# Ten tables by one-hot matmul, 32-column Gram matmuls and wide copies in a recommender tower

## What was changed

Tables 6, 10 and 11 join the one-hot lookup over all samples, so ten tables are looked up that way and sixteen are gathered, in four groups of four a tile; the half-width table goes. Nine groups of gathered rows are transposed during the one-hot stage. The copy of a group into XT walks the four slots innermost. The Gram product is one matmul a sample, 32 weights' columns by 28 moving columns, written to the 32 PSUM partitions of the sample's place in its group of four; a tile fills two banks. The blocks then lie together, and are copied with 16 copies a tile (the last tile in two halves of 16). The stages have a new order.

```diff
-ONEHOT = [5, 9, 21, 22, 2, 3, 4]
-PARTLY, PARTLY_FROM = 6, 2
-GATHERED = [f for f in range(N_TABLES) if f not in ONEHOT + [PARTLY]] + [PARTLY]
+ONEHOT = [5, 9, 21, 22, 2, 3, 4, 6, 10, 11]
+GATHERED = [f for f in range(N_TABLES) if f not in ONEHOT]
+AHEAD = 9
...
-    return [(0, SIDE - QUADS), (SIDE - QUADS, SIDE)] if t == LAST else [(0, SIDE)]
+    return [(0, QUADS), (QUADS, SIDE)] if t == LAST else [(0, SIDE)]
...
+SCHEDULE = (
+    "weights1 gram0.0 weights2 rows2.1 weights3 parts0.0 gram1.0 one0 relu0 "
+    "rows2.2 parts1.0 hidden0 one1 relu1 bias0 two0 rows2.3 gram2.0 "
+    "parts2.0 rows3.0 hidden1 bias1 two1 one2 relu2 rows3.1 hidden2 bias2 two2 rows3.2 rows3.3 "
+    "gram3.0 gram3.1 parts3.0 parts3.1 one3 relu3 one4 relu4 hidden3 bias3 hidden4 two3"
+)
...
-        if 1 <= i <= len(GROUPS):
-            steps += [("rows", 0, i - 1), ("out", "rows", 0, i - 1)]
+        if 1 <= i <= AHEAD:
+            at = divmod(i - 1, len(GROUPS))
+            steps += [("rows", *at), ("out", "rows", *at)]
...
-            return (XT[:, t, :, s:s + k].rearrange("d p s -> d s p"),
-                    src[:, 0:k * P].rearrange("d (s p) -> d s p", s=k))
+            return XT[:, t, :, s:s + k], src[:, 0:k * P].rearrange("d (s p) -> d p s", s=k)
...
-            t, s0 = BATCHES[batch]
-            bank, n = gram_bank(batch), rows_of(j)
-            src = psum[32 * i:32 * i + n, bank:bank + 2, :].rearrange("p b (q c) -> p (b q) c", q=4)
-            src = src[:, :, COLS * i:COLS * (i + 1)].rearrange("p q (m x) -> p x m q", x=4)[:, j, :, :]
-            dst = Z[32 * j:32 * j + n, t % 2, :, :].rearrange("p m (i q) -> p i m q", i=4)
-            return dst[:, i, :, s0 // 4:s0 // 4 + QUADS], src
+            q0, q1 = part_pieces(t)[x]
+            bank, n, halves = gram_bank(t) + q0 // QUADS, rows_of(j), (q1 - q0) // QUADS
+            src = psum[32 * i:32 * i + n, bank:bank + halves, 0:QUADS * COLS]
+            src = src.rearrange("p b (q m x) -> p x m b q", m=SOURCES, x=4)[:, j, :, :, :]
+            dst = Z[32 * j:32 * j + n, t % 2, :, SIDE * i + q0:SIDE * i + q1]
+            return dst.rearrange("p m (b q) -> p m b q", b=halves), src
...
-                    for q in range(QUADS):
-                        quad = XT[:, t, s0 + 4 * q:s0 + 4 * q + 4, :]
-                        last = nc.tensor.matmul(psum[:, bank + q // 4, q % 4 * P:q % 4 * P + 4 * COLS],
-                                                quad, quad[:, :, 0:COLS], start=True, stop=True)
+                    for q in range(q0, q1):
+                        for i in range(4):
+                            sample, at = XT[:, t, 4 * q + i, :], q % QUADS * COLS
+                            last = nc.tensor.matmul(psum[32 * i:32 * i + 32, bank + q // QUADS, at:at + COLS],
+                                                    sample, sample[:, 0:COLS], start=True, stop=True)
```

More of the change, by code:

```diff
@@ L44 @@
 SPREAD = 112
-ONEHOT = [5, 9, 21, 22, 2, 3, 4]
-PARTLY, PARTLY_FROM = 6, 2
-GATHERED = [f for f in range(N_TABLES) if f not in ONEHOT + [PARTLY]] + [PARTLY]
+ONEHOT = [5, 9, 21, 22, 2, 3, 4, 6, 10, 11]
+GATHERED = [f for f in range(N_TABLES) if f not in ONEHOT]
 SLOT_DENSE = 26
-SLOTS_ONEHOT = [24, 25, 19, 20, 21, 22, 23]
+SLOTS_ONEHOT = [24, 25, 16, 17, 18, 19, 20, 21, 22, 23]
 SLOTS_GATHERED = [s for s in range(F) if s not in SLOTS_ONEHOT + [SLOT_DENSE]]
@@ L56 @@
 GROUP = 4
-GROUPS = [list(range(g, min(g + GROUP, len(GATHERED)))) for g in range(0, len(GATHERED), GROUP)]
-def group(t, g):
-    return [k for k in GROUPS[g] if t < PARTLY_FROM or GATHERED[k] != PARTLY]
+GROUPS = [list(range(g, g + GROUP)) for g in range(0, len(GATHERED), GROUP)]
+AHEAD = 9
 BIAS_ROW = P - 1
@@ L69 @@
 LAST = TILES - 1
-BATCH = 32
-BATCHES = [(t, s) for t in range(TILES) for s in range(0, P, BATCH)]
 SIDE = P // 4
-QUADS = BATCH // 4
+QUADS = SIDE // 2
 I_ACT, I_DVE = (0, 1), (2, 3)
@@ L151, in order @@
         steps += [("out", "onehot", i)]
-        if 1 <= i <= len(GROUPS):
-            steps += [("rows", 0, i - 1), ("out", "rows", 0, i - 1)]
[L154 to L177, removed]
+        if 1 <= i <= AHEAD:
+            at = divmod(i - 1, len(GROUPS))
+            steps += [("rows", *at), ("out", "rows", *at)]
+    for word in SCHEDULE.split():
+        name = word.rstrip("0123456789.")
+        at = [int(x) for x in word[len(name):].split(".")]
+        steps += [(name, *at)]
+        if name == "gram":
+            steps += [("pairs", *at)]
+        elif name in ("rows", "hidden"):
+            steps += [("out", name, *at)]
     return steps
@@ L185, in tower @@
     n_onehot = len(ONEHOT)
-    rows_per_part = [tables[f].shape[0] // PART for f in ONEHOT + [PARTLY]]
+    rows_per_part = [tables[f].shape[0] // PART for f in ONEHOT]
     max_rows = max(rows_per_part)
@@ L236, in tower @@
         ps1 = [psum[:, 6, :]] * LAST
-        ps1 += [gram[:, 2 + half, 0:H1 // 2] for half in range(2)]
+        ps1 += [gram[:, half, 0:H1 // 2] for half in range(2)]
         ps2 = psum[:, 7, 0:H2]
@@ L278, in tower @@
         stored = sem("stored")
-        banks = [("dense",)] + [s for s in order() if s[0] in ("rows", "hidden") or s == ("onehot", n_onehot)]
+        banks = [("dense",)] + [s for s in order() if s[0] in ("rows", "hidden")]
         copied = [s[1:] for s in order() if s[0] == "out"]
-        blocks = [(i, c) for i in range(n_onehot + 1) for c in range(rows_per_part[i])]
+        blocks = [(i, c) for i in range(n_onehot) for c in range(rows_per_part[i])]
         dve_blocks = [b for b in blocks if not by_act(rows_per_part[b[0]], b[1])]
         act_blocks = [b for b in blocks if by_act(rows_per_part[b[0]], b[1])]
[L291 to L298, removed]
         def written(bank):
-            if bank[0] == "onehot" and bank[1] < n_onehot:
+            if bank[0] == "onehot":
                 return onehot_used, sum(rows_per_part[:bank[1] + 1])
@@ L310, in bank_to_XT @@
         def bank_to_XT(bank):
-            if bank == ("onehot", n_onehot):
-                src = featT[:, banks.index(bank) % 2, 0:(TILES - PARTLY_FROM) * P]
-                return (XT[:, PARTLY_FROM:TILES, :, SLOTS_GATHERED[-1]], src.rearrange("d (t p) -> d t p", p=P))
             if bank[0] == "onehot":
@@ L321, in bank_to_XT, with gram_bank, pairs_done, pair_block @@
             _, t, g = bank
-            k = len(group(t, g))
+            k = GROUP
             s = SLOTS_GATHERED[GROUPS[g][0]]
-            return (XT[:, t, :, s:s + k].rearrange("d p s -> d s p"),
-                    src[:, 0:k * P].rearrange("d (s p) -> d s p", s=k))
+            return XT[:, t, :, s:s + k], src[:, 0:k * P].rearrange("d (s p) -> d p s", s=k)
         def repeats_of(bank):
             slot = SLOT_DENSE if bank[0] == "dense" else None
-            if bank[0] == "onehot" and bank[1] < n_onehot:
+            if bank[0] == "onehot":
                 slot = SLOTS_ONEHOT[bank[1]]
             return [(XT[:, :, :, s], bank_to_XT(bank)[1]) for s in REPEATS.get(slot, [])]
-        def gram_bank(batch):
-            return 4 if batch == len(BATCHES) - 2 else 0 if batch == len(BATCHES) - 1 else 2 * (batch % 2)
-        def pair_block(batch, i, j):
-            t, s0 = BATCHES[batch]
-            bank, n = gram_bank(batch), rows_of(j)
-            src = psum[32 * i:32 * i + n, bank:bank + 2, :].rearrange("p b (q c) -> p (b q) c", q=4)
-            src = src[:, :, COLS * i:COLS * (i + 1)].rearrange("p q (m x) -> p x m q", x=4)[:, j, :, :]
-            dst = Z[32 * j:32 * j + n, t % 2, :, :].rearrange("p m (i q) -> p i m q", i=4)
-            return dst[:, i, :, s0 // 4:s0 // 4 + QUADS], src
+        def gram_bank(t):
+            return 2 * (t % 2)
+        def pairs_done(t, x):
+            return PAIR_COPIES * (PARTS_UP_TO[t] + x + 1)
+        def pair_block(t, x, i, j):
+            q0, q1 = part_pieces(t)[x]
[4 more added lines that the diff above has]
+            return dst.rearrange("p m (b q) -> p m b q", b=halves), src
         def by_side(tile):
@@ L377, in load_table @@
                     sp.wait_ge(lo_ready, i - 1)
-                src = tables[(ONEHOT + [PARTLY])[i]].rearrange("(p r) d -> p r d", r=r)
+                src = tables[ONEHOT[i]].rearrange("(p r) d -> p r d", r=r)
                 for first, end in ((0, SPREAD), (SPREAD, PART)):
@@ L401, in _ @@
             sp.dma_start(w1_raw[:, :, :], w1_pairs).then_inc(w1_loaded, 16)
-            load_ids(n_onehot)
-            load_table(n_onehot)
             sp.wait_ge(y_ready, TILES)
@@ L415, in _ @@
                         pool.wait_ge(*written(("rows", t - 2, g)))
-                    for k in group(t, g):
+                    for k in GROUPS[g]:
                         f = GATHERED[k]
@@ L446, in _ @@
                             act.wait_ge(onehot_ready_act, n)
-                        nc.scalar.activation(block(distance, i), ids_of(i), ACT.Abs,
+                        nc.scalar.activation(distance[0:PART, :], onehot_ids[i % 3][0:PART, :], ACT.Abs,
```

(63 more changed lines are left out.)

## What the kernel has to compute

```python
combined = jnp.concatenate([dense[:, None, :], e], axis=1)
inter = jnp.einsum('bfd,bgd->bfg', combined, combined)[:, TRIU_I, TRIU_J]   # 351 pairs
h = jnp.concatenate([dense, inter, dense], axis=1)
h = jnp.maximum(h @ W_top1 + b_top1, 0.0)     # 607 -> 512
h = jnp.maximum(h @ W_top2 + b_top2, 0.0)     # 512 -> 256
y = h @ W_top3                                # 256 -> 1
```

## Baseline

| | |
|---|---|
| time, median of 3 runs | 130.34 us (130.14 to 131.72) |
| the profiled execution | 131.73 us, span in the trace 129.9 us |
| TensorE matmul busy | 105.5 us, 618 instructions |
| VectorE / ScalarE / GpSimd busy | 78.9 / 88.4 / 78.5 us |
| mean granted TensorE clock | 0.974 |

### One profiled run, no edit

How to read it: one execution, slowest core, us unless ns; L and a number is a source line. 1 busy time by engine, 2 the same in 40 slices (tenths; PEclk the granted TensorE clock), 3 DMA queues, 4 the chain that set the end, 5 groups by cost and what they waited for, 6 DMA issues and landing times. The chain is left out here.

```text
span 129.9 us, 2056 instructions
## 1 busy us (share of the span) xinstructions
PE 105.5 (81%) x618; PEld 88.4 (68%) x618; DVE 78.9 (61%) x232; ACT 88.4 (68%) x210; POOL 78.5 (60%) x78
## 2 busy tenths in 40 slices
PE   6929983959989896877689999728999898896691
PEld 6917862738668576777577899515899668885670
DVE  5189529768969660757489995670047831878502
ACT  3057599999999973999989599553058944973130
POOL 1778877887878887877778878777778600000000
PEclk9996899999999999999999999997799999999999
DMA  1799999969899612211212112112212100000000
GB/s 52 228 254 311 268 357 259 262 172 228 247 268 334 150 39 49 61 49 52 58 43 66 40 40 59 42 43 64 52 51 62 42 20 0 0 5 0 0 0 1
DMA packets 6716, 14.06 MB, mean 108 GB/s; under 512 B 2217, under 2 KB 2986, under 8 KB 6706
## 3 DMA queue, kind: packets, MB, share of 16 engines
q1 hardware_dynamic: 4338, 9.08, 25.7%
q0 software_dynamic: 2368, 4.85, 13.9%
HBM read 13.93 MB, written 0.00 MB: 107 GB/s over the span
## 5 line engine op out<-in xcount | busy, mean ns | idle before, releaser
L418 POOL DMA_INDIRECT rows<-tbl,index x74 | 78.3, 1058 | 24.6 <-issue 21.9
L557 DVE COPY Z<-psum 32x56 f32<-32x56 f32 (+1 forms) x128 | 27.7, 216 | 21.9 <-PE psum L685 18.1
L426 ACT ACTIVATE XT<-psum 128x512 f32<-128x512 f32 (+2 forms) x34 | 32.6, 1060 | 4.6 <-PE psum L661 3.6
L685 PE MATMUL psum<-XT 128*128 128x112 f32 x256 | 31.2, 276 | 5.1 <-ACT XT L426 4.0
L426 ACT ACTIVATE Z<-psum 32x56 f32<-32x56 f32 (+1 forms) x128 | 26.4, 206 | 12.9 <-PE psum L685 10.1
L685 PEld LDWEIGHTS psum<-XT 128*128 128x128 f32 x256 | 29.7, 192 | 6.8 <-ACT XT L426 5.0
L527 DVE TENSOR_SCALAR onehot_dve<-onehot_ids,row_id 125x512 fp32r<-125x512 int32 (+1 forms) x60 | 23.7, 463 | 3.3 <-DMA onehot_ids<-ids_by_table 3.2
L643 PE MATMUL psum<-onehot_dve,table_hi 125*128 125x512 f32 (+1 forms) x60 | 19.3, 394 | 6.0 <-ACT table_hi L426 5.9
L643 PE MATMUL psum<-onehot_dve,table_lo 125*128 125x512 f32 (+1 forms) x60 | 20.0, 410 | 1.4 <-DVE table_lo L502 1.3
L643 PEld LDWEIGHTS psum<-onehot_dve,table_hi 125*128 125x128 f32 x60 | 10.7, 190 | 9.0 <-ACT table_hi L426 6.7
L661 PE MATMUL psum<-ident,rows 128*128 128x128 f32 x74 | 11.7, 276 | 5.8 <-DMA rows<-tbl,index 3.0
(11 more groups left out here) (43 smaller groups left out, 83.4 us busy)
## 6 DMA issues: line engine op xcount, KB each, us to landing
tables_raw<-tbl SPq DMA_DIRECT2D x4, 560.0 KB
onehot_ids<-ids_by_table SPq DMA_DIRECT2D x8, 256.0 KB, 6.7
tables_raw<-tbl SPq DMA_DIRECT2D x4, 448.0 KB
rows<-tbl,index POOLq DMA_INDIRECT x74, 2.6
w_raw<-w_pairs SPq DMA_DIRECT2D x1, 768.0 KB, 7.1
w1d<-w_dense SPq DMA_DIRECT2D x1, 512.0 KB, 6.1
w2s<-w SPq DMA_DIRECT2D x1, 512.0 KB
tables_raw<-tbl SPq DMA_DIRECT2D x4, 65.0 KB
```

Of the source, the lines that this page charges most:

```text
L418: pool.indirect_dma_start(rows[:, t % 2, k, :], None, tables[f], bass.IndirectOffsetOnAxis(ap=index[:, t, f:f + 1], axis=0),).then_inc(gat ...
L426: return nc.scalar.activation(dst, src, ACT.Copy)
L557: nc.vector.tensor_copy(*pair_block(batch, i, j)).then_inc(pairs_dve, 1)
L685: last = nc.tensor.matmul(psum[:, bank + q // 4, q % 4 * P:q % 4 * P + 4 * COLS], quad, quad[:, :, 0:COLS], start=True, stop=True)
```

## Forecast, written ahead of the run

One-hot rounds pace the kernel until the Gram starts at 66 us, then TensorE leads: about 42 us of other work makes 108, plus 17.5 us of overlapping Gram matmuls gives 125.5 us, range 118 to 139.

## Timing with the edit

New time over old: 1.056, so slower.

The changed kernel takes 138.3 us (137.6 to 139.83, 4 runs) against 131.03 us (130.14 to 133.35) for the kernel before: 1.056 times as long, 95% interval 1.044 to 1.068. The profiled execution took 138.41 us, its span in the trace is 136.6 us, and the mean granted clock of TensorE is 0.875. Some runs of a kernel take 1.5 to 4% longer than its quickest; the ratios and their intervals leave such runs out, the medians and ranges do not.

A forecast was written before the change was run, and what follows sets the result against it.

The forecast's parts named there:

- the upper end: Top of the range, 139 us: strips do not overlap, Gram work stays at 31 us, three added tables paid in full.
- The start of the Gram: Before the Gram products: three more full one-hot tables move the first Gram batch from 49.90 to 66 us.
- the copy into XT: Copies of looked-up rows, now writing four neighbours at a time: estimated to save 1 us over the one-hot stage.
- The Gram work: Gram matmuls on TensorE: four successive ones in different column strips overlap by nearly half, 31.2 us becoming 17 to 18.
- The rest of the way behind the first Gram: From first Gram batch to last sum, without Gram matmuls: 47 us falls to about 42, serial waits remaining.
- the tail behind the last merge: End of the kernel, after the last merge: claimed unchanged at 6.6 us.
- the other 35 us: Part of the estimated 42 us behind the first Gram that lies outside the Gram matmuls and the 6.6 us tail.
- The sum: Whole kernel: 108 us plus 17.5 us of Gram work gives 125.5 us.
- VectorE's pair copies: 128 pair copies of 27.7 us become 40 longer ones, an estimated 14 us, little of it on the path.
- The gathers: Gathers fall from 74 to 64 and end near 90 us instead of 103, ahead of their use.
- The way to the other side: Gram strips do not overlap, 31 us stays, three added tables paid in full: 139 us; slower by over 2% given 0.36.

## Looking back

### Why the prediction was wrong

It said 125.5 us and faster; the kernel takes 138.3 us and is slower. That the time lies inside the stated range of 118 to 139 us is luck: the upper end stood for column strips that do not overlap, and they do.

**The main cause of the outcome.** The ten-table split puts the first Gram matmul 15.7 us later (65.64 instead of 49.90 us), and what lies behind it got only 9.0 us shorter (71.0 us to the end of the span instead of 80.0 us). The split alone, with the old Gram, already takes 140.07 us. The new Gram should have repaid it and did not, because its instructions reach TensorE more slowly than TensorE executes them: 13.7 us of bursts and 10.5 us of holes between them, in which TensorE stands still. With the Gram operands read as bfloat16, which drops the lower half of each number and halves the instructions, the changed kernel takes 126.29 us and the part behind the first Gram matmul 59.0 us; with each of those matmuls issued twice, so that the count is the full one again, 135.07 us. With half the instructions the split costs little: the old one takes 126.41 us, on another chip.

**The start of the Gram (said 66, measured 65.64 us): right.** Three more rounds and a small gain from the copy into XT: a round went from 5.78 to 5.33 us. With the new split and the old copy the Gram started at 67.38 us, so the copy was worth 1.7 us, where 1 us was estimated.

**The Gram work (said 17 to 18 us, measured 24.5 us): the step that failed.** The forecast asked whether four matmuls in different column strips overlap, and priced the array alone. There it was too cautious: the bursts are 13.7 us against 31.2 us, 2.3 times as quick. The Trainium skill, "TensorE: Matmul & The Clock Gate", section "Part 3: Packing small matmuls — row/col tiling", gives 2.38 times for three column tiles, at 512 columns; here there are four strips, and 2.3 is not yet their limit. With 56 columns the bursts took 15.9 us; if twice the columns cost the wide matmuls twice their 31.2 us, an estimate that no run checks, the strips are 3.9 times as quick. But the forecast put at nothing that 1024 pairs of weight load and matmul had to be supplied in place of 256. That the supply was the limit is seen four ways. The bursts end every 128 pairs, at the same counts whether a matmul streams 28 or 56 columns (24.5 and 25.0 us of Gram). Halving the instructions cuts the holes from 10.5 to 1.7 us. The queue that carries instructions moved more, in the page's list of DMA queues, before and after:

```profile
q8 instruction: 5, 0.08, 0.3%
```

```profile
q8 instruction: 11, 0.18, 0.6%
```

0.18 MB in 11 transfers is 16.4 KB each. And the transfers of this queue stand just ahead of the ends of the holes. From 108 to 120.3 us the changed kernel moves nothing else:

```profile
DMA packets 1, 0.02 MB, mean 1 GB/s; under 512 B 0, under 2 KB 0, under 8 KB 0
q8 instruction: 1, 0.02, 0.7%
```

This transfer runs from 116.58 to 117.97 us in the trace, and TensorE resumes at 119.51 us, after a hole of 2.37 us. All 26 holes in the six kernels with the new Gram end 1.25 to 1.60 us after such a transfer has ended. After a hole of the changed kernel the next transfer starts 1.05 to 1.34 us later and takes 0.92 to 1.41 us. With the time until TensorE resumes, that makes 3.4 to 4.0 us from block to block in unbroken supply, while the 128 pairs take about 2 us to run. Other traffic is not needed for a hole: the transfer that ran alone took 1.39 us, and its hole is the longest.

The Trainium skill, "Runtime: NRT & Kernel Launch", section "Instruction fetch mechanics", says that an engine's instruction memory is refilled in blocks of 16 KiB, 256 instructions; 128 pairs are 256 instructions, so the trace agrees on the block. The same section calls the cost of a block's boundary mostly hidden; here it is 1.0 to 2.4 us at a boundary inside a Gram stage, and the measurement decides.

**The rest of the way behind the first Gram (said 42 us, measured 44.6 us: 134.76 − 65.64 − 24.5).** The missing 2.6 us are as much as the tail behind the last merge grew: the forecast held it unchanged at 6.6 us, and it took 9.3 us, at a lower granted clock. The same stretch before and after (columns: window, length, busy time of PE, PEld, DVE, ACT and POOL, granted clock, DMA share, GB/s):

```profile
121.44:128.07 6.63, 5.71 (x35) 4.66 (x35) 1.66 (x4) 1.42 (x4) 0.00 (x0) 1.00 0.00 0
```

```profile
125.46:134.76 9.30, 8.38 (x35) 6.98 (x35) 0.84 (x2) 1.53 (x4) 0.00 (x0) 0.68 0.00 0
```

The forecast took the clock as it was. That the other 35 us came out is luck, for the estimate had no working and the clock cost time there too. The granted clock from the first Gram matmul on fell from 0.98 to 0.81. Windows of the changed kernel around tile 2's Gram, in the same columns:

```profile
91.65:93.34 1.69, 0.00 (x0) 0.00 (x0) 0.00 (x0) 0.00 (x0) 1.39 (x2) 1.00 0.26 63
93.34:95.40 2.06, 2.05 (x128) 1.86 (x128) 0.00 (x0) 0.00 (x0) 1.45 (x3) 0.64 0.19 50
95.40:97.35 1.95, 0.00 (x2) 0.01 (x2) 0.00 (x0) 0.00 (x0) 1.41 (x2) 0.50 0.19 57
97.35:105.10 7.75, 6.58 (x25) 4.85 (x26) 4.94 (x12) 3.85 (x10) 0.94 (x1) 0.50 0.07 19
```

TensorE stood in a hole, worked 2.05 us, stood in the next, and then ran at 1.2 GHz for 7.75 us. The same second-layer matmuls took, in the timeline, tile 0 and then tile 1:

```profile
86.76 1.99 PE L681 MATMUL psum<-w2s,h1T 128*128 128x256 f32 x8
...
101.89 3.78 PE L681 MATMUL psum<-w2s,h1T 128*128 128x256 f32 x8 [1.17 <-ACT h1T L388]
```

Over the whole part the matmuls other than the Gram's are busy 35.6 us (49.32 − 13.7), against 27.8 us (58.95 − 31.2) in the kernel with the new split and the old Gram, whose clock there is 0.98. These 7.9 us and the 10.5 us of holes make 18.4 us, about the 17.5 us by which the Gram's own matmuls got quicker; both kernels need 71.0 us behind their first Gram matmul. That the holes alone bring the clock down is not shown: in the bfloat16 kernel, with one hole left, it still averages 0.83 there, and with 56 columns and as many holes the whole execution averaged 0.901 to 0.925 over four runs, against 0.839 to 0.875 with 28.

**The sum was not closed on the kernel before.** It ended at the last sum on VectorE (128.07 us in the trace), while the measured time was 130.34 us and the profiled execution 131.73 us. In the changed kernel 3.5 us lie between the last sum at 134.76 us and the 138.3 us. With them the same forecast would have been 129 us, within 2% of the kernel before. The four differences, 3.5 + 7.0 + 2.6 − 0.4, make the 12.8 us.

**The smaller points.** VectorE's pair copies came out as estimated (14 us, measured 13.8 us), and little of them is on the path (2% of the span, and 2% for ScalarE's). The gathers did not end near 90 us but at 98.4 us, since a gather took 1191 ns instead of 1058 ns on average; the last groups are transposed only from 113.3 us, and TensorE waited for no gathered row, so this cost nothing. The way to the other side that the forecast named had the right time (139 us) for the wrong reason: the strips do overlap.

### What to carry to other kernels

Count the instructions that a stage issues and not only the work in them: here a pair took some 13 ns to run and 27 to 31 ns to supply. Such a stage is bounded by its blocks of instructions until the count goes down (fewer passes, wider matmuls) or longer matmuls stand between the short ones. Before work is moved onto a second path to relieve a first, ask which time it leaves empty: halving the instructions gained 5.6 us (131.99 to 126.41 us, on two chips) while the gathers held the kernel, and 12.0 us once they did not. And run the sum once over the kernel before, to its measured time, before comparing it with that time.

### What the runs showed of the hardware that was not expected

- The pace of short matmuls in the bursts hardly depends on their work: 13.4 ns a pair with 28 columns of fp32 (13.7 us / 1024), 15.5 ns with 56 columns, 12.1 ns with 28 columns of bfloat16 (6.2 us / 512). The wide ones before took 122 ns a pair (31.2 us / 256).
- In unbroken supply a block of 128 pairs came every 3.4 to 4.0 us (holes end at 69.24, 72.65 and 76.38, and at 93.34 and 97.35 us), 27 to 31 ns a pair, about twice the time that TensorE needs for it. A transfer of 16384 bytes took 0.92 to 1.41 us of that, and TensorE resumed 1.25 to 1.55 us after it had ended.
- The copy of four transposed slots into XT that writes four neighbours at a time takes 0.60 us late in the changed kernel, where the copy that writes each slot apart took 1.03 us.
